# Scan units of 4 states by 32 channels with quarter tiles, and the next chunk's dt and u prepared on GpSimd and ScalarE

**Profile.** The page is one execution under the profiler, slowest core; times in us unless marked ns, Lnnn a source line. Parts: engine busy times, 40 slices in busy tenths (PEclk is TensorE's granted clock), DMA queues, the critical chain, the costliest instruction groups (busy, mean ns, idle before and its releaser), DMA issues.

```text
span 709.9 us, 4811 instructions; the slowest of 8 cores (698.4 to 709.9 us)
## 1 busy us (share of the span) xinstructions
PE 416.8 (59%) x1336; PEld 132.7 (19%) x1336; DVE 590.4 (83%) x503; ACT 322.4 (45%) x387; POOL 362.1 (51%) x211
## 2 busy tenths in 40 slices
PE   0955403567747906794478267566674767266576
PEld 0822101113512200230012002111210221001012
DVE  3363247689498898999999999997999899999985
ACT  4212462693332646564348334642583247331523
POOL 1000103367254468585766576574574766576640
PEclk9977765865586955787559657957795779555779
DMA  5001159958443459476998696859555947795511
GB/s 153 0 1 60 30 107 239 269 129 183 96 90 96 111 118 190 105 173 154 203 199 197 167 224 160 182 164 191 145 132 154 187 120 209 187 186 150 165 42 60
DMA packets 31651, 101.60 MB, mean 143 GB/s; under 512 B 3844, under 2 KB 4484, under 8 KB 31112
## 3 DMA queue, kind: packets, MB, share of 16 engines
q1 hardware_dynamic: 30624, 99.63, 59.5%
q10 hardware_dynamic: 1000, 1.66, 0.8%
HBM read 81.35 MB, written 9.44 MB: 128 GB/s over the span
## 4 chain that ended last, share of the span: by engine, by line
DVE 40%; PE 22%; issue 18%; DMA 9%; ACT 6%; POOL 2%; SPq 1%; DVEq 0%; ACTq 0%; POOLq 0%
DVE state L1080 13%; DVE banks L1071 11%; PE banks L1376 4%; DVE dt L948 3%; PE banks L1358 3%; DMA dtb<-dt_scratch 3%; DMA u<-rl 2%; DVE e_z L939 2%; DMA xt<-in_x 2%; PE banks L1243 2%; PE banks L1346 2%; PE banks L1291 2%; DVE rl L945 2%; ACT dtb L818 2%; PE banks L1324 2%
## 5 line engine op out<-in xcount | busy, mean ns | idle before, releaser
L615 POOL TENSOR_TENSOR state<-state,c_all 128x1024 f32<-128x1024 f32 x127 | 305.1, 2405 | 193.1 <-DVE state L1080 150.8
L1080 DVE TENSOR_TENSOR_SCAN state<-dtb,banks 128x1024 f32<-128x1024 f32 x128 | 292.6, 2286 | 7.9 <-ACT dtb L818 3.0
L1358 PE MATMUL banks<-u,late_wb 96*128 96x512 bf16 x256 | 105.4, 505 | 203.3 <-DVE state L1080 163.3
L818 ACT ACTIVATE dtb<-dtb,a_neg 128x1024 f32<-128x1024 f32 x128 | 143.6, 1142 | 125.8 <-DMA dtb<-dt_scratch 124.1
L1071 DVE TENSOR_TENSOR banks<-banks,b_all 128x1024 f32<-128x1024 f32 x128 | 155.1, 1212 | 13.0 <-PE banks L1358 12.9
L1376 PE MATMUL banks<-state,late_w 128*32 128x512 f32 x512 | 97.8, 849 | 1.8 <-DVE state L1171 1.8
L1358 PEld LDWEIGHTS banks<-u,late_wb 96*128 96x128 bf16 x256 | 18.7, 108 | 322.2 <-DVE state L1080 253.4
L1243 PE MATMUL banks<-xs,wtap 128*128 128x512 f32 x64 | 42.1, 797 | 9.6 <-issue 9.6
L572 POOL TENSOR_TENSOR gsm<-gm 128x2 f32<-128x2 f32 x4 | 0.8, 193 | 61.9 <-DVE gm L978 61.9
L681 ACT ACTIVATE e_x<-e_z 128x1024 bf16<-128x1024 f32 x7 | 7.4, 1057 | 54.2 <-DVE e_z L950 54.2
L948 DVE TENSOR_TENSOR dt<-rl,e_z 128x512 f32<-128x512 f32 x16 | 25.3, 1581 | 0.6
(11 more groups left out here) (178 smaller groups left out, 544.9 us busy)
## 6 DMA issues: line engine op xcount, KB each, us to landing
dtb<-dt_scratch SPq DMA_DIRECT2D x128, 512.0 KB, 5.9
xs<-xn SPq DMA_DIRECT2D x16, 256.0 KB, 7.7
b_all<-bc_scratch SPq DMA_DIRECT2D x8, 512.0 KB, 5.6
u<-e_x SPq DMA_DIRECT2D x16, 256.0 KB, 7.6
c_all<-bc_scratch SPq DMA_DIRECT2D x8, 512.0 KB, 8.2
x_scratch<-xt SPq DMA_DIRECT2D x2, 1024.0 KB, 6.2
dt_scratch<-dt SPq DMA_DIRECT2D x8, 256.0 KB, 2.2
dt_scratch<-dt SPq DMA_DIRECT2D x16, 128.0 KB, 2.6
```

Source lines behind the costliest of these rows:

```text
L615: pool.tensor_tensor(v, v, c_all[:, c % 2, :], ALU.mult).then_inc(gated, 1)
L818: act.activation(dtb[:, k, :], dtb[:, k, :], ACT.Exp, scale=a_neg[:, 4 * UNITS[g][0] + UNITS[g][1]:4 * UNITS[g][0] + UNITS[g][1] + 1]).the ...
L1080: dve.tensor_tensor_scan(state[:, n % STATES, :], dtb[:, k, :], ub[:, g % 2, :], 0.0, ALU.mult, ALU.add).then_inc(scanned, 1)
L1358: last = pe.matmul(ub[:, g % 2, h * HALF:(h + 1) * HALF], spr[:, (q + 2 * h) % 4, :], u3[:, c % 2, r, h * HALF:(h + 1) * HALF], start=True ...
```

**Old kernel.**

| what | before |
|---|---|
| time, median of 3 runs | 713.88 us (711.33 to 714.77) |
| time of the profiled execution | 711.68 us |
| span of its slowest core (core 5) | 709.9 us |
| VectorE busy | 590.4 us, 83% |
| TensorE matmul busy | 416.8 us, 59% |
| GpSimd busy | 362.1 us, 51% |
| ScalarE busy | 322.4 us, 45% |
| VectorE busy between 294 and 458 us | 162.4 of 164 us |
| moved by DMA | 101.60 MB, 143 GB/s |
| largest shares of the chain that ended last | DVE 40%, PE 22%, issue 18%, DMA 9% |

**Task.**

```python
x = x + _L0_conv_ref(_gn(x), L0_conv_negative_dict)
x = x + _L1_conv_ref(_gn(x), ...)
...
xc = silu(conv1d(xi) + conv_b)
dt = softplus(einsum('blr,er->ble', dt, dt_proj_w) + dt_proj_b)
A = -exp(A_log)
def step(h, inp):
    dt_t, B_t, C_t, x_t = inp
    dA = exp(dt_t[:, :, None] * A)
    h = dA * h + (dt_t * x_t)[:, :, None] * B_t[:, None, :]
    y = einsum('bds,bs->bd', h, C_t)
...
y = (y + xc * D_param) * silu(z)
return einsum('bld,od->blo', y, out_proj_w)
```

**Patch.** A unit becomes 4 states by 32 channels. dt and u are both stored to DRAM and broadcast as quarters: four tiles of 32 channels repeated for four states, each loaded once a chunk and used by four units, with one buffer each. The decays get a ring of three of their own. TensorE spreads B (not u) once in four units, in float32, into one PSUM pair; the product has one PSUM pair. C is loaded for each group of four units (three buffers). In the loop, ScalarE computes (exp + 1) and minus 1, and GpSimd the four steps to dt and u, in whole tiles, at half units 13 to 17; TensorE's and ScalarE's preparation comes some 4 to 6 half units earlier. The state ring goes from 7 to 6 tiles, and the sum over the states follows 3 units behind instead of 5. The first chunk's preparation stays on VectorE.

```diff
-RING = 5
-STATES = 7
-BEHIND = 5
+NQ = 4
+NG = NU // NQ
+SPREAD_ROWS = 2 * 32
+DECAYS = 3
+C_SLOTS = 3
+STATES = 6
+BEHIND = 3
 AHEAD = 1
-LOADED = 4
-PARTS = 3
-
-UNITS = [(2 * (i // 8) + i % 2, i % 8 // 2) for i in range(NU)]
...
-PE_SEQ = {7: ["prep_xc0"], 9: ["prep_xc1"], 12: ["prep_z"], 14: ["prep_raw0", "prep_raw1"], 16: ["prep_bc"]}
-ACT_SEQ = {12: ["prep_silu"], 16: ["prep_raw0"], 17: ["prep_raw1", "prep_dt_exp", "prep_bc0"],
-           18: ["prep_dt_ln", "prep_bc1"], 22: ["prep_u_high"], 23: ["prep_u_mid"]}
-DVE_SEQ = {7: ["post_gate"], 19: ["prep_dd"], 20: ["prep_lost", "prep_add0"], 21: ["prep_add1"]}
-POOL_SEQ = {21: ["prep_u_rest"], 24: ["prep_u_low"]}
-SP_SEQ = {20: ["prep_bc_store", "prep_bc_load"], 22: ["prep_store"], 26: ["prep_u_part0", "prep_u_part1"],
-          27: ["prep_u_part2"]}
-PE_BATCH = {(0, 12): ["post_out", "a_group0"], (0, 22): ["a_sim00"], (0, 24): ["c_mean0", "a_norm0"],
+PE_SEQ = {3: ["prep_xc0"], 5: ["prep_xc1"], 6: ["prep_z"], 8: ["post_out"], 9: ["prep_raw0", "prep_raw1"],
+          10: ["prep_bc"]}
+ACT_SEQ = {8: ["prep_silu"], 9: ["post_take0", "post_take1"], 10: ["prep_raw0"],
+           11: ["prep_raw1", "prep_dt_exp", "prep_dt_one", "prep_bc0"], 12: ["prep_dt_ln", "prep_bc1"]}
+DVE_SEQ = {6: ["post_gate"]}
+POOL_SEQ = {13: ["prep_lost"], 14: ["prep_add"], 15: ["prep_dt"], 17: ["prep_u"]}
+SP_SEQ = {6: ["group_load2"], 14: ["group_load3"], 16: ["prep_bc_store"], 20: ["prep_store"], 22: ["prep_c_load0"],
+          24: ["prep_load0"], 26: ["prep_load1"], 28: ["prep_load2"], 29: ["prep_c_load1"], 30: ["prep_load3"]}
...
-        ub = mb[:, 4:8, :].rearrange("p (k h) l -> p k (h l)", k=2)
-
-
-        dt = sb("dt", [P, L])
-        dtb = sb("dtb", [P, RING, L])
-        u3 = sb("u3", [PARTS * 32, 2, 4, L], BF16)
+        bp = mb[:, 4:6, :].rearrange("p h l -> p (h l)")
+        product = mb[:, 6:8, :].rearrange("p h l -> p (h l)")
+
+
+        dtq = sb("dtq", [P, NQ, L])
+        uq = sb("uq", [P, NQ, L])
+        cg = sb("cg", [P, C_SLOTS, L])
+        decays = sb("decays", [P, DECAYS, L])
...
-            def stack_u(m, par, part):
-
-                await_((u_high, u_mid, u_low)[part], m + 1)
-                await_(ub_full, 16 * (m - 1))
-                sp.dma_start(u3[32 * part:32 * part + 32, par, :, :], u_parts[part]).then_inc(s_u3, 16)
-
-            def store_bc(m, par):
+            def store_u(m, par):
+
+                await_(u_full, 2 * m + 2)
+                sp.dma_start(u_s[par, :, 0:HALF], u[:, 0:HALF]).then_inc(s_ust, 16)
+                sp.dma_start(u_s[par, TURN:P, HALF:L], u[0:TURN, HALF:L]).then_inc(s_ust, 16)
+                sp.dma_start(u_s[par, 0:TURN, HALF:L], u[TURN:P, HALF:L]).then_inc(s_ust, 16)
+
+            def store_c(m, par):
 
                 await_(bc_copied, 2 * m + 2)
                 for h in range(2):
-                    sp.dma_start(bc_s[par, :, h * HALF:(h + 1) * HALF],
-                                 bcs[32 * h:32 * h + 32, :]).then_inc(s_bcst, 16)
-
-            def load_bc(m, par, which=slice(0, 2)):
-
-                await_(s_bcst, 32 * (m + 1))
-                await_(bx_done, 16 * (m - 1))
-                await_(gated, 16 * (m - 1))
-                for dst, first, done in ((b_all, 0, s_ball), (c_all, NS, s_call))[which]:
-                    src = bc_s[par, first:first + NS, :].unsqueeze(1).broadcast_to((NS, 8, L))
-                    sp.dma_start(dst[:, par, :], src).then_inc(done, 16)
-
-            def load_unit(b, c, g):
-
-                n = 64 * b + 16 * c + g
-                k = n % RING
-                await_(scanned, n - RING + 1)
-                if g == 0:
-                    await_(s_dtst, 48 * (4 * b + c + 1))
-                q, r = UNITS[g]
-                src = dt_s[c % 2, 32 * q + r:32 * q + 32:4, :].partition_broadcast(NS)
-                dst = dtb[:, k, :]
-                sp.dma_start(dst, src).then_inc(s_dtb[k], 16)
+                    sp.dma_start(c_s[par, :, h * HALF:(h + 1) * HALF],
+                                 bcs[32 * h + NS:32 * h + 32, par, :]).then_inc(s_cst, 16)
+
+            def load_c(m, i):
+
+                k = NG * m + i
+                await_(s_cst, 32 * (m + 1))
+                await_(gated, NQ * (k - C_SLOTS + 1))
+                src = c_s[m % 2, NS // NG * i:NS // NG * (i + 1), :].unsqueeze(1).broadcast_to((NS // NG, 32, L))
+                sp.dma_start(cg[:, k % C_SLOTS, :], src).then_inc(s_cg[k % C_SLOTS], 16)
+
+            def load_dt(m, q):
+
+                await_(s_dtst, 48 * (m + 1))
+                await_(decayed, NU * m - NQ + q + 1)
+                src = dt_s[m % 2, 32 * q:32 * q + 32, :].unsqueeze(0).broadcast_to((P // 32, 32, L))
+                sp.dma_start(dtq[:, q, :], src).then_inc(s_dtq[q], 16)
+
+            def load_u(m, q):
+
+                await_(s_ust, 48 * (m + 1))
+                await_(bx_done, NU * m - NQ + q + 1)
+                src = u_s[m % 2, 32 * q:32 * q + 32, :].unsqueeze(0).broadcast_to((P // 32, 32, L))
+                sp.dma_start(uq[:, q, :], src).then_inc(s_uq[q], 16)
...
-                if name == "prep_u_rest":
-
-                    pool.wait_ge(u_high, m + 1)
-                    pool.tensor_tensor(u[:], u[:], u_parts[0], ALU.subtract).then_inc(u_rest, 1)
-                elif name == "prep_u_low":
-
-                    pool.wait_ge(u_mid, m + 1)
-                    pool.tensor_tensor(u_parts[2], u[:], u_parts[1], ALU.subtract).then_inc(u_low, 1)
+                if name == "prep_lost":
+
+                    pool.wait_ge(dt_less, m + 1)
+                    pool.tensor_tensor(e_z[:], e_x[:], e_z[:], ALU.subtract).then_inc(dt_parts, 1)
+                elif name == "prep_add":
+
+                    pool.wait_ge(dt_ln, m + 1)
+                    pool.tensor_tensor(rl[:], rl[:], ll[:], ALU.add).then_inc(dt_parts, 2)
+                elif name == "prep_dt":
+
+                    pool.wait_ge(dt_parts, 3 * (m + 1))
+                    pool.tensor_tensor(dt[:], rl[:], e_z[:], ALU.add).then_inc(dt_copied, 2)
+                elif name == "prep_u":
+
+                    pool.wait_ge(dt_copied, 2 * (m + 1))
+                    pool.tensor_tensor(u[:], dt[:], xc[:, (c + 1) % 2, :], ALU.mult).then_inc(u_full, 2)
...
+                elif name == "prep_dt_one":
+
+                    act.wait_ge(dt_exp, m + 1)
+                    at_least(act, s_ust, 48 * m)
+                    act.activation(e_z[:], e_x[:], ACT.Identity, bias=1.0).then_inc(dt_more, 1)
+                    act.wait_ge(dt_more, m)
+                    act.activation(e_z[:], e_z[:], ACT.Identity, bias=minus[:, 0:1]).then_inc(dt_less, 1)
...
-                act.wait_ge(s_dtb[k], 16 * (n // RING + 1))
-                act.activation(dtb[:, k, :], dtb[:, k, :], ACT.Exp, scale=a_neg[:, 4 * UNITS[g][0] + UNITS[g][1]:4 * UNITS[g][0] + UNITS[g][1] + 1]).then_inc(decayed, 1)
+                if g < NQ:
+                    act.wait_ge(s_dtq[g], 16 * (4 * b + c + 1))
+                at_least(act, scanned, n - DECAYS + 1)
+                act.activation(decays[:, n % DECAYS, :], dtq[:, g % NQ, :], ACT.Exp,
+                               scale=a_neg[:, g:g + 1]).then_inc(decayed, 1)
...
-                if g == 0:
-                    dve.wait_ge(s_ball, 16 * (4 * b + c + 1))
-                dve.wait_ge(ub_full, n + 1)
-                v = ub[:, g % 2, :]
-                dve.tensor_tensor(v, v, b_all[:, c % 2, :], ALU.mult).then_inc(bx_done, 1)
+                if g < NQ:
+                    dve.wait_ge(s_uq[g], 16 * (4 * b + c + 1))
+                if g % NQ == 0:
+                    dve.wait_ge(b_full, n // NQ + 1)
+                at_least(dve, scanned, n)
+                dve.tensor_tensor(product, bp, uq[:, g % NQ, :], ALU.mult).then_inc(bx_done, 1)
 
             def scan(b, c, g):
 
                 n = 64 * b + 16 * c + g
-                k = n % RING
                 dve.wait_ge(bx_done, n + 1)
                 dve.wait_ge(decayed, n + 1)
                 at_least(dve, summed, n - STATES + 1)
-                dve.tensor_tensor_scan(state[:, n % STATES, :], dtb[:, k, :], ub[:, g % 2, :], 0.0,
+                dve.tensor_tensor_scan(state[:, n % STATES, :], decays[:, n % DECAYS, :], product, 0.0,
...
-            def spread_u(b, c, g):
-
-                n = 64 * b + 16 * c + g
-                at_least(pe, scanned, n - 1)
-                if g == 0:
-                    pe.wait_ge(s_u3, 16 * PARTS * (4 * b + c + 1))
-                q, r = UNITS[g]
+            def spread_b(k):
+
+                m, i = divmod(k, NG)
+                pe.wait_ge(bc_copied, 2 * (m + 1))
+                at_least(pe, bx_done, NQ * k)
                 for h in range(2):
-                    last = pe.matmul(ub[:, g % 2, h * HALF:(h + 1) * HALF], spr[:, (q + 2 * h) % 4, :],
-                                     u3[:, c % 2, r, h * HALF:(h + 1) * HALF], start=True, stop=True)
-                last.then_inc(ub_full, 1)
```

(137 more changed lines are left out.)

9 lines of the change are left out of this document (removed), and 10 rows, old and new, of tables (ACT_BATCH, DVE_BATCH, PE_BATCH).

**Estimate beforehand.** The prediction took VectorE to bound the kernel where the change acts, 99% busy between 294 and 458 us. It summed 713.9 - 68 (preparation) + 15 (hand-overs) + 8 (spread of B) + 7 (ScalarE) to about 676 us, range 654 to 703 us.

**After the run.** The kernel now needs 29.1% more time.

| what | before | after |
|---|---|---|
| time, median | 714.33 us (711.33 to 716.77) | 922.4 us (920.77 to 923.12) |
| ratio after to before, 95% interval | | 1.2912 (1.2859 to 1.2966) |
| span of the slowest core (core 5 in both) | 709.9 us | 920.1 us |
| VectorE busy | 590.4 us | 533.0 us |
| VectorE idle (span less busy) | 119.5 us | 387.1 us |

The change made the kernel 208 us slower. VectorE works 57.4 us less, as the change meant, and stands idle 267.6 us more; the two together are the 210.2 us that the span grew by. So the question is only what VectorE waits for.

What follows compares the result with a forecast made beforehand.

Steps and rivals of the forecast that it cites:

- quarter tiles with one buffer: At chunk borders, the quarter tiles of dt and u were to cost some microseconds, saved again at the start.
- its slow case: B's spread adds 43 us at 31 borders, late decays and quarter loads 28 us, hand-overs 15 us: about 732 us; slower: 0.09.
- the preparation's 68 us on VectorE: Five operations preparing the next chunk's dt and u leave VectorE, taking about 68 us off the path.
- The hand-over between scan and multiply: With one product buffer each multiply waits for the scan before it: about 0.12 us a unit, 15 us over 128.
- a shorter start: At the kernel's start, no longer splitting u saves as much as quarter tiles cost at chunk borders, some microseconds.
- The spread of B in float32: On TensorE once in four units, four instructions of about 0.8 us exceed a scan by about 1 us; 8 us in all.
- ScalarE's bunched preparation: ScalarE's preparation bunched ahead of the decays, which run one unit ahead, costs about 1 us a chunk, 7 us.

**Why the prediction was wrong.**

The main cause is the form of the new loads. The prediction allowed quarter tiles with one buffer "some microseconds" at chunk borders, which the start of the kernel was to save again, so that its sum had nothing for them; its slow case had 4 us a chunk for them and late decays together. That is the step that failed. It looked at their buffers only and gave no reason for the speed of the loads. In the kernel before a load of 512 KB landed after 5.9 us (median) with others in flight, and the DMA engines together moved up to 269 GB/s. The new broadcasts have a slowest dimension of 4 instead of 16. In the changed kernel such a load takes about 5 us during which no other of its kind moves: 4 packets at a time are under way and the 16 DMA engines are together busy for 26%, at 105 GB/s; eight quarter loads and two of C come at each border, and VectorE waited 183.6 us in all for u. With the copies ordered so that 32 is the slowest dimension, same bytes, buffers and order, the DMA share at the border was 92% at 246 GB/s, the wait for u 17.2 us and the time 738.7 us instead of 922.4 us. So 184 us of the 208 us are shown to be this. Issuing each load as four of 32 partitions, with nothing else moved, gave 745.9 us and a wait for u of 16.4 us.

A second step failed as well. With the loads mended the kernel still took 738.7 us, slower than before (714.1 us) and above the predicted range of 654 to 703 us. The prediction took the preparation's 68 us on VectorE as 68 us of the kernel's time; they were worth 26 us.

The other steps, point by point:

- The kernel is bound by VectorE, and about 68 us of preparation leave it. VectorE's busy time did fall, by 57.4 us. The durations of its instructions add up to 609.5 us before and 539.7 us after, 69.8 us less, but 12.4 us in which two of them overlapped, which the busy time counts once, are gone; 8.3 us of these were between a scan and the multiply behind it. Worth on the path is another thing: with the loads mended, putting the preparation back on VectorE took the time from 738.7 to 764.4 us, 26 us and not 68 us. VectorE had 204 us of idle time in the first of the two kernels and 171 us in the second, and 25.9 of these 33 us were waits for decays. With the preparation back, VectorE's busy time was that of before (591.0 and 590.4 us), and the kernel was 50 us slower than before: that is the cost of the other parts of the change.
- The hand-over between scan and multiply was put at 0.12 us. The pitch of a unit went from 3.45 to 3.59 us, 0.14 us. The size for one unit held. The 15 us for all 128 units is an upper bound, as 0.09 us of it is overlap that only 96 multiplies of before had; what the term is worth in the kernel's time was not run alone.
- Quarter loads at the border were to be paid by a shorter start. With the loads mended VectorE did not wait for u at any of the seven later borders, but the start grew: the first multiply began at 113.9 us, after a wait of 13.9 us for u, and at 118.9 us in the changed kernel, against 110.2 us before.
- The spread of B in float32 was put at 8 us. Its four instructions took 2.08 us together at the lower clock, less than the 2.29 us scan over them, although the mean of one is 975 ns: they overlap, where the prediction had put them one after the other. With the mended loads the multiply after such a spread came 0.1 us late (3.69 instead of 3.59 us). The waits for it were 9.1 us there, 7.2 us of them in a single wait, while VectorE had waited 12.9 us for the old spread of u. The term was too large.
- ScalarE's bunched preparation was put at 7 us. VectorE waited 41.9 us for decays in the changed kernel and 37.0 us with the loads mended, against 3.0 us before. Here the mechanism was right and the size off by five. With ScalarE's preparation spread over more units the wait was 28.7 us and the time 728.2 us, 10.5 us less; a wait for a matmul of the dictionary that stood behind the same preparation fell by 6.1 us in that run, too.
- The slow case of the prediction, 732 us, is close to the kernel with mended loads, 738.7 us, by luck: half of what it added, 43 us, was for the spread of B, which cost almost nothing, and it took the full 68 us of the preparation off. It had no term for loads on a few DMA engines, though the slowest dimension of 4 stands in the diff.

With the loads mended 24.6 us over before remain (738.7 against 714.1 us, the median of the runs of before taken beside it). By the two profiles (spans 737.1 and 709.9 us), VectorE works 57.7 us less and idles 84.9 us more. Of that, 34.0 us are waits for decays and 17.2 us for u, all in the first chunk. Another 28.9 us are the growth of four groups of waits for TensorE in the other stages, the dictionary, the norms and a projection (17.5 from 8.9, 13.9 from 6.4, 13.2 from 7.8 and 11.2 from 3.8 us). The longest of them, 13.3 us, was for the dictionary matmul that stood behind ScalarE's preparation, and it was 7.6 us with that preparation spread out. Why the others grew was not tried and stays open; the change also moved some steps of these stages by a few half units.

**What to carry to other kernels.**

Before a broadcast load changes its form, look at the slowest dimension of both sides, not at its bytes: here the new loads made the DMA traffic 27% smaller, but with 4 in place of 16 the kernel was 29% slower. When the chain of waits leads through DMA while the DMA share is low and flat, compute how many engines' worth of work that share is, and look at how long the issues take. And work taken from a full engine is worth only what does not come back as a wait for the engine that must feed it; place the feeder's new work between its deadlines.

**What the runs showed of the hardware.**

Loads whose slowest dimension was 4 ran one after another with 4 packets of 4 KB at a time, 159 ns each, while several stood in the queue. They also blocked the queue that issues them: issues rose from 0.51 us to between 4.6 and 9.9 us, and the loads of the next chunk's input, with other forms, stood behind them (one took 4.57 us to issue at 549.31 us). The Trainium skill's page "DMA: Bandwidth & Descriptors", section "Rules for kernel authors", advises to put a dimension whose size is a multiple of 16 outermost; the 32 of the mended loads is one, and the 92% agrees.

In the kernel before, an addition of 512 columns on VectorE took between 691 and 2741 ns (median 693 ns). The seven long ones, 2.71 us and more, each began about 0.53 us after a GpSimd operation of 2.7 us and ended about 0.55 us after it (one ran for 2.73 us from 398.86 us, the GpSimd operation for 2.71 us from 398.32 us); beside the nine short ones GpSimd was idle. The multiply and the scan, which have an operand in PSUM, kept their 1.21 and 2.29 us beside the same GpSimd operations. So the preparation looked dearer on VectorE than its columns where it met a GpSimd operation; what it cost GpSimd was about 2.35 us for each operation of 1024 columns.
